# One block of a state space layer with experts on 8 cores: unit matrices in PSUM, more work on GpSimd, new orders

**Trace summary.** One profiled execution on the slowest core, in us unless ns is written; L12 is line 12 of the kernel. 1 busy time (PEld: TensorE's weight loads), 2 busy tenths in 40 slices (PEclk: granted clock), 3 DMA queues, 4 the chain that ended last, 5 costly groups with the idle time before them and its releaser, 6 DMA issues.

```text
span 94.9 us, 1421 instructions; the slowest of 8 cores (91.9 to 94.9 us)
## 1 busy us (share of the span) xinstructions
PE 84.7 (89%) x487; PEld 65.6 (69%) x487; DVE 60.4 (64%) x142; ACT 41.8 (44%) x101; POOL 16.2 (17%) x19
## 2 busy tenths in 40 slices
PE   3989999249999989999999967999999999999880
PEld 1337988148899956977986845686789987445770
DVE  2451489995084679999999999999961220030321
ACT  3321468500799799951022999603304041305200
POOL 0050000050005022005005005432800202600000
PEclk9999999966999999999999999999999999999999
DMA  1979998997109738999999999999800000000001
GB/s 24 275 153 275 354 311 299 327 350 307 33 0 314 181 98 213 257 408 444 318 286 292 340 373 361 286 314 359 376 17 0 0 0 0 0 0 0 7 0 55
DMA packets 5766, 19.00 MB, mean 200 GB/s; under 512 B 448, under 2 KB 3456, under 8 KB 4736
## 3 DMA queue, kind: packets, MB, share of 16 engines
q1 hardware_dynamic: 5472, 18.67, 61.8%
q10 hardware_dynamic: 288, 0.25, 0.8%
HBM read 18.75 MB, written 0.16 MB: 199 GB/s over the span
## 4 chain that ended last, share of the span: by engine, by line
PE 40%; DMA 36%; SPq 12%; ACT 7%; issue 2%; DVE 1%; DVEq 0%
DMA wo_sb<-in_wo 18%; DMA wx_sb<-in_wx 17%; PE bank L849 7%; PE bank L832 6%; PE bank L809 6%; PE bank L749 5%; SPq L247 5%; PE bank L712 4%; PE bank L865 4%; ACT wo_sb L548 3%; ACT xsT L539 2%; SPq L251 2%; PE bank L787 2%; PE bank L822 2%; DMA decay_rows<-warm 2%
## 5 line engine op out<-in xcount | busy, mean ns | idle before, releaser
L280 DVE SCALAR_TENSOR_TENSOR acc<-bank,pack_b,acc 128x255 f32<-128x255 f32 (+2 forms) x42 | 17.9, 472 | 10.0 <-ACT acc L513 5.6
L712 PE MATMUL bank<-xrT,wx_sb 128*128 128x256 f32 x68 | 17.5, 408 | 3.3 <-DMA wx_sb<-in_wx 3.1
L712 PEld LDWEIGHTS bank<-xrT,wx_sb 128*128 128x128 f32 x68 | 13.4, 206 | 5.6 <-issue 3.2
L749 PE MATMUL bank<-wgu_sb,xr 128*128 128x352 f32 x40 | 12.9, 466 | 1.5 <-ACT wx_sb L534 1.5
L749 PEld LDWEIGHTS bank<-wgu_sb,xr 128*128 128x128 f32 x40 | 7.2, 190 | 5.1 <-ACT wx_sb L534 1.8
L513 ACT ACTIVATE acc<-bank,pack_b 128x256 f32<-128x256 f32 x16 | 8.4, 556 | 3.3 <-PE bank L712 3.3
L297 DVE TENSOR_TENSOR_SCAN m<-m,eye 128x512 f32<-128x512 f32 x8 | 9.3, 1204 | 0.0
L658 POOL TENSOR_TENSOR cp<-cp,xsT 128x512 f32<-128x512 f32 x4 | 5.1, 1274 | 21.9 <-DVE cp L334 21.9
L652 POOL TENSOR_TENSOR acc<-acc,last_tap 128x506 f32<-128x506 f32 x3 | 3.8, 1258 | 26.3 <-DVE acc L280 26.3
L809 PE MATMUL bank<-wo_sb,cp 128*128 128x256 f32 x32 | 8.0, 388 | 0.0
L738 PE MATMUL bank<-xrT,wz_sb 128*128 128x128 f32 x64 | 7.9, 277 | 0.0
(11 more groups left out here) (118 smaller groups left out, 121.8 us busy)
## 6 DMA issues: line engine op xcount, KB each, us to landing
wgu_sb<-in_wgu SPq DMA_DIRECT2D x5, 704.0 KB, 17.5
wz_sb<-in_wz SPq DMA_DIRECT2D x1, 2048.0 KB, 14.5
m<-decay_rows SPq DMA_DIRECT2D x2, 1024.0 KB, 10.8
wo_sb<-in_wo SPq DMA_DIRECT2D x1, 2048.0 KB, 16.9
mi_sb<-in_mi SPq DMA_DIRECT2D x2, 1024.0 KB, 28.6
wd_sb<-in_wd SPq DMA_DIRECT2D x1, 1792.0 KB, 24.4
wx_sb<-in_wx SPq DMA_DIRECT2D x3, 512.0 KB, 15.4
cp<-decay_rows SPq DMA_DIRECT2D x2, 512.0 KB, 12.1
```

The source lines that it names most:

```text
L280: ins = dve.scalar_tensor_tensor(a, pb[:, jj * SEQ:jj * SEQ + SEQ - s], conv_w[:, tile, TAPS - 1 - s:TAPS - s], a, ALU.mult, ALU.add)
L712: ins = pe.matmul(pb[:, jj * SEQ:jj * SEQ + SEQ], w[:, k, jj * P:jj * P + P], xrT[:, k, :], start=(k == 0), stop=(k == KH - 1))
L749: ins = pe.matmul(pb[:, 0:BLK], xnT[:, k, :], w[:, gu, k, :], start=(k == 0), stop=(k == KH - 1))
```

**Timings so far.**

| | before |
|---|---|
| median of 3 runs | 97.35 us (96.91 to 101.79) |
| the profiled execution: its time | 96.82 us |
| its span, slowest core | 94.9 us (cores 91.9 to 94.9) |
| TensorE matmul busy | 84.7 us (89%), 487 matmuls |
| TensorE weight load busy | 65.6 us (69%) |
| VectorE busy | 60.4 us (64%) |
| ScalarE busy | 41.8 us (44%) |
| GpSimd busy | 16.2 us (17%), 19 instructions |
| moved by DMA | 19.00 MB, mean 200 GB/s |

**Task.**

```python
def mamba2(xn, ...):                       # 256 features, 32 heads of 64, 64 states, 4 taps
    xz = xn @ in_proj_w.T                  # z (2048), xBC (2176), dt (32)
    xc = silu(causal_conv(xBC) + conv_b)   # x_conv, B, C
    dt = softplus(dt_proj + dt_bias); A = -exp(A_log)
    h  = exp(A * dt_t) * h + dt_t * x_t * B_t         # scan over time
    y  = h . C_t + D * x_t
    y  = rmsnorm(y * silu(z), mnorm_w)
    return y @ out_proj_w.T
h = mamba2(rmsnorm(xn, ln1_w)); x1 = xn + h
gate, up = rmsnorm(x1, ln2_w) @ mlp_in_w.T            # 1024 each
s = x1 + (silu(gate) * up) @ mlp_out_w.T
g = silu(shared_expert(xn) + sum over the top 2 of 8 experts)   # 176 wide, shared 352
out = x + s * g                                       # x: 4 x 256 x 256, f32, xn = layernorm(x)
```

**Modification.** The last taps of units 3, 5 and 7, so far VectorE's, join those of 2, 4 and 6 on GpSimd. The multiplication of `m` by B.C, and the gating of three of the four quads, go to GpSimd. The four unit matrices that the scans add are copied to a PSUM bank, which stays theirs. `wz` is loaded in two halves, behind the last two chunks of `wx`. The decays are stored by two transfers of ScalarE's queue, the second with the heads regrouped so that the broadcast to `cp` reads whole rows of 8 KB. The program orders of ScalarE, VectorE, GpSimd and TensorE and the order of the PSUM fills are new; the bodies of VectorE's and ScalarE's steps became functions with the same instructions.

```diff
-LAST_TAP_UNITS = (2, 4, 6)
+LAST_TAP_UNITS = (2, 3, 4, 5, 6, 7)
...
-        s2 = sb("s2", [P, 2, P])
+        s_own = sb("s_own", [P, P])
+        s_pre = sb("s_pre", [P, P])
         x_state = sb("x_state", [P, DIN])
         xdt = sb("xdt", [P, DIN])
         m = sb("m", [P, GROUPS, 4, P])
-        eye4 = sb("eye4", [P, 4 * P])
...
+        def gate(eng, q):
+            await_read(eng, ("y", q))
+            await_read(eng, ("z", q))
+            made(eng.tensor_tensor(g[:, q, :], g[:, q, :], sz[:, q, :], ALU.mult), "g_ready" if q < QUADS - 1 else "last_g_ready")
...
-                if n == 2:
-                    sp.dma_start(wz_sb[:], wz).then_inc(loaded_wz, 16)
-            for n in range(2):
-                sp.dma_start(wgu_sb[:, n, :], wgu[:, n]).then_inc(loaded_gu[n], 16)
-
-            reached(sp, "decay_t_ready")
-            sp.dma_start(decay_rows.rearrange("s h t -> h s t"), decay_t).then_inc(decays_out, 16)
-            sp.wait_ge(decays_out, 16)
-            by_pair = decay_rows[1].rearrange("(j a) t -> a j t", a=2)
+                if n >= len(WX_CHUNKS) - 2:
+                    half = n - len(WX_CHUNKS) + 2
+                    cols = slice(half * DIN // 2, (half + 1) * DIN // 2)
+                    sp.dma_start(wz_sb[:, :, cols], wz[:, :, cols]).then_inc(loaded_wz[half], 16)
+            sp.dma_start(wgu_sb[:, 0, :], wgu[:, 0]).then_inc(loaded_gu[0], 16)
+
+            sp.wait_ge(decays_out, 2 * 16)
             for n in range(2):
                 heads = slice(n * HEADS // 2, (n + 1) * HEADS // 2)
                 sp.dma_start(m[:, n * GROUPS // 2:(n + 1) * GROUPS // 2, :, :].rearrange("p d h t -> p (d h t)"),
                              decay_rows[0, heads, :].rearrange("h t -> (h t)").partition_broadcast(P)).then_inc(decays_in[n], 16)
                 if n == 0:
                     for a in range(2):
-                        sp.dma_start(cp[HD * a:HD * a + HD, :, :], by_pair[a].partition_broadcast(HD)).then_inc(carried_in, 16)
+                        heads = slice(a * HEADS // 2, (a + 1) * HEADS // 2)
+                        sp.dma_start(cp[HD * a:HD * a + HD, :, :].rearrange("p j t -> p (j t)"),
+                                     decay_rows[1, heads, :].rearrange("h t -> (h t)").partition_broadcast(HD)).then_inc(carried_in, 16)
+                    sp.dma_start(wgu_sb[:, 1, :], wgu[:, 1]).then_inc(loaded_gu[1], 16)
...
+                    await_full(dve, "eye")
                 place = m[:, d, :, :].rearrange("p h t -> p (h t)")
-                made(dve.tensor_tensor_scan(place, place, eye4[:], 0.0, ALU.mult, ALU.add), "scanned")
-
-            def weigh_decays(d):
-                reached(dve, "scanned", d + 1)
-                await_read(dve, "sb")
-                made(dve.tensor_tensor(m[:, d, :, :], m[:, d, :, :], s2[:, 0, :].unsqueeze(1).to_broadcast([P, 4, P]), ALU.mult),
-                     "m_ready")
...
+                if q == QUADS - 1:
+                    gate(dve, q)
...
+            def decays():
+                pb = await_full(act, "cum")
+                reached(act, "first_zeroed")
+                made(act.activation(decay_t.rearrange("h s t -> h (s t)")[:, 1:2 * P], pb[0:HEADS, P + 1:3 * P], ACT.Exp), "decay_t_ready")
+                reached(act, "decay_t_ready")
+                act.dma_start(decay_rows[0], decay_t[:, 0, :]).then_inc(decays_out, 16)
+
+                act.dma_start(decay_rows[1].rearrange("(a j) t -> j a t", a=2), decay_t[:, 1, :]).then_inc(decays_out, 16)
+                is_free(act.activation(carry[:], pb[:, 0:HEADS], ACT.Exp), "cum")
+
+            def place_bc():
+                pb = await_full(act, "sb")
+                made(act.activation(s_own[:], pb[:, 0:P], ACT.Copy), "sb_ready")
+                is_free(act.activation(s_pre[:], pb[:, P:2 * P], ACT.Copy), "sb")
+
+            def place_eye():
+
+                pb = await_free(act, "eye")
+                act.wait_ge(loaded_a, 16)
+                is_full(act.activation(pb[:, :].rearrange("p (h t) -> p h t", h=4), ident.unsqueeze(1).to_broadcast([P, 4, P]), ACT.Copy), "eye")
...
+            def weigh_decays(d):
+                reached(pool, "scanned", d + 1)
+                reached(pool, "sb_ready")
+                made(pool.tensor_tensor(m[:, d, :, :], m[:, d, :, :], s_own[:].unsqueeze(1).to_broadcast([P, 4, P]), ALU.mult),
+                     "m_ready")
...
+            add_last_tap(2)
+            add_last_tap(3)
+            add_last_tap(4)
+            add_last_tap(5)
+            weigh_decays(0)
+            add_last_tap(6)
+            weigh_decays(1)
+            add_last_tap(7)
+            weigh_decays(2)
+            weigh_decays(3)
+            weigh_decays(4)
...
             open_clock_gate(WARM[1])
             for k in range(KH):
                 await_read(pe, ("xr", k))
+            transpose_xn()
+            project_dt()
+            route()
             project_x(0)
-            project_dt()
             project_x(1)
+            project_x(2)
             project_x("bc")
-            transpose_xn()
-            project_x(2)
             project_x(3)
-            route()
-            project_x(4)
             cumulate()
             gate_z(0)
+            project_x(4)
+            project_x(6)
+            transpose_x(0)
             project_x(5)
             gate_z(1)
-            project_x(6)
-            transpose_x(0)
             project_x(7)
             match_bc()
...
             transpose_x1()
+            hidden_t(2)
             hidden_t(3)
+            mlp_in(0, 0, ("mg", 0))
+            mlp_in(1, 0, ("mg", 1))
+            mlp_in(0, 1, ("mu", 0))
+            mlp_in(1, 1, ("mu", 1))
+            mlp_hidden_t(0)
             experts_down(range(7, FT))
-            mlp_in(0, 0, ("mg", 0))
-            mlp_in(0, 1, ("mu", 0))
-            mlp_in(1, 0, ("mg", 1))
-            mlp_hidden_t(0)
+            mlp_hidden_t(2)
             mlp_hidden_t(1)
-            mlp_in(1, 1, ("mu", 1))
             mlp_down(0)
+            mlp_hidden_t(3)
             mlp_down(1)
-            mlp_hidden_t(2)
-            mlp_hidden_t(3)
             mlp_down(2)
             mlp_down(3)
```

More of the change, by code:

```diff
@@ L174, in build @@
         loaded_gu = [sem(f"loaded_gu{n}") for n in range(NBLK)]
-        loaded_wz, loaded_wd, loaded_wo = sem("loaded_wz"), sem("loaded_wd"), sem("loaded_wo")
+        loaded_wz = [sem(f"loaded_wz{n}") for n in range(2)]
+        loaded_wd, loaded_wo = sem("loaded_wd"), sem("loaded_wo")
         loaded_mi, loaded_mo = [sem(f"loaded_mi{n}") for n in range(MBLK)], sem("loaded_mo")
@@ L353, in _ @@
[L353 to L361, removed]
@@ L395, in _ @@
[L395 to L405, removed]
-            reached(dve, "route_step", 1)
@@ new lines, in sigmoid_sum, with sigmoid, best, best_index @@
+            def sigmoid_sum():
+                await_read(dve, "gate")
+                made(dve.tensor_scalar(score[:], score[:], 1.0, None, ALU.add), "route_step")
+            def sigmoid():
+                reached(dve, "route_step", 1)
+                made(dve.reciprocal(score[:], score[:]), "route_step")
+            def best():
+                reached(dve, "route_step", 2)
+                made(dve.max(top[:], score[:]), "route_step")
+            def best_index():
+                reached(dve, "route_step", 3)
+                made(dve.max_index(top_i[:], top[:], score[:]), "route_step")
+                made(dve.tensor_scalar(wsum[:], top[:, 0:1], top[:, 1:2], 1e-20, ALU.add, ALU.add), "route_step")
@@ new lines, in both_masks, with expert_weights, scale_last_out @@
+            def both_masks():
+                reached(dve, "route_step", 9)
+                made(dve.tensor_tensor(wsc[:], mask0[:], mask1[:], ALU.add), "route_step")
+            def expert_weights():
+                reached(dve, "route_step", 10)
+                made(dve.tensor_scalar(comb[:], wsc[:], wnorm[:, 0:1], ROUTED_SCALE, ALU.mult, ALU.mult), "comb_ready")
+            def scale_last_out():
+                dve.wait_ge(loaded_wo, 16)
+                dve.wait_ge(loaded_c, 16)
+                for j in range(CT - 4, CT):
+                    ins = dve.tensor_scalar(wo_sb[:, j, :], wo_sb[:, j, :], small["mnorm"][:, j:j + 1], None, ALU.mult)
+                made(ins, "last_wo_scaled")
@@ L493, in _, with result @@
                          "mh_ready")
-            await_read(dve, "down")
-            reached(dve, "xg_step", 2)
-            for half in range(2):
+            def result(half):
+                await_read(dve, "down")
+                reached(dve, "xg_step", 2)
                 cols = slice(half * P, half * P + P)
@@ L502, in _ @@
                 made(dve.tensor_tensor(out_sb[:, cols], out_sb[:, cols], xg[:, cols], ALU.add), "out_ready")
+            normalise()
+            place_xr()
+            bias_dt()
+            sigmoid_sum()
+            negate_dt()
+            add_one()
+            sigmoid()
+            best()
+            rounding()
+            best_index()
```

(87 more changed lines are left out.)

432 lines of the change are left out of this document (213 added, 219 removed), and 3 rows, old and new, of the table FILL_ORDER.

**Forecast.** TensorE was taken to bound the kernel. From 97.0 us, savings of 6.1 us (3.1 + 1.5 for units 4 and 5, 1.5 for ScalarE's transfer) less 1.0 us given back: 97.0 - 6.1 + 1.0 = 91.9 us, range 89.5 to 95.5.

**After the run.** Run time went down by 1.7%.

The kernel after took 95.92 us, the median of 10 executions (94.78 to 97.69), against 97.33 us for 10 of the kernel before. The ratio is 0.983, with a 95% interval of 0.977 to 0.988: faster by 1.7%, clear of noise; whether it is more than 2% stays open. The ratios leave out the executions with one die more than 1% behind the other at a lower clock, or more than 1.5% above the fastest of their kernel, while the medians and ranges have them all. The profiled execution of after took 95.01 us (before: 96.82 us), with a span of 92.9 us (before: 94.9 us).

A forecast was written before the change was run, and what follows sets the result against it.

The forecast's parts named there:

- The wait for the weights of x units 4 and 5 and the slow clock behind it: TensorE idle from 17.1 to 20.21 us, then unit 4's group at 3.41 instead of 1.89 us; both go, 3.1 + 1.5 us.
- The 1.5 us wait for ScalarE near 57.6 us: TensorE waits 1.53 us at 57.56 us for a gate block's transfer behind the scaling of `wo`; counted as gone.
- Only 1.0 us would be given back: New short TensorE waits: at the start, dt and gate ahead of unit 0; at the end, after transposing `x1`; 1.0 us.
- The decays leave earlier, so most of the hole in the transfers closes: Transfers near 24 to 28 us: earlier decays close most of the hole, so `wo` and what waits for it come sooner.
- The weighings on GpSimd count for nothing: Eight weighings moved to GpSimd free VectorE of four pairs of 1.27 us or more; nothing counted, VectorE does not bound.
- The rival: Mid-kernel, two TensorE pauses of 3 us, each with 1.5 us of slow clock; ends near 101 us; chance of slower 0.05.

**Why the prediction was too low.**

The prediction said 91.9 us (89.5 to 95.5) from 97.0 us; measured were 95.92 us against 97.33 us. The direction was right; of the 5.1 us that were forecast 1.4 us came.

**The wait for the weights of x units 4 and 5 and the slow clock behind it (3.1 + 1.5 us) would go. Right, but it did not set the time.** In the kernel after TensorE has no wait for these weights on any core, and units 4 and 6 take 1.8 us each where unit 4 took 3.4 us. Yet with `wz` put back ahead of these weights alone, which brought waits of 0.5 to 2.9 us back on five cores, the kernel took 0.973 of before, no worse than the change's own 0.983 (the two were not timed side by side).

**The 1.5 us wait for ScalarE near 57.6 us would go, because `wo` comes sooner. It went, mostly for another reason; this is luck.** It stood behind two rounds of scaling `wo`. In the new order the third gate block is multiplied at 42.5 us instead of 49.2 us and transferred at 44.5 us instead of 57.1 us, ahead of all scaling, which starts at 49.0 us. `wo` did land sooner, at 47.6 us instead of 51.5 us.

On the core that was argued on, core 0, the span fell from 94.9 to 88.9 us, 6.0 us.

**The main cause.** The time is that of the slowest of eight cores. All the pauses that were forecast to go did go, but in each recorded execution of the change some core ended 4 to 8 us behind the fastest, by losses in new places, and the span of the slowest core fell by 2.0 us only in the profiled executions. In the profiled execution the slowest core ends 4.0 us behind the fastest, by a late clock at the start: on core 1 the first 36 unit matmuls took 11.05 us instead of 8.02 us. In the eleven other executions of the change recorded with it the slowest core had a mean granted clock of 0.982 (six times) or 0.964 (five times), and the traces of the change and its variants, told below, show what goes with 0.982: a wait of 2 to 3 us in the middle that the old pauses used to hide, with half speed behind it.

**Only 1.0 us would be given back, for short waits at the start and the end. This is the step that failed.** Against a forecast of 91.9 us it was too small by about 4 us. The forecast read one core and took it for the kernel. The time is that of the slowest of eight, and this term was larger and different on the others:

- **A late clock.** On three of the eight cores the new start cost about 5 us. The change puts the three small groups (transpose of xn, dt, gate) ahead of the large x units, right behind the warm-up matmuls. On cores 1, 3 and 4 TensorE then stayed at half speed until about 17.2 us (an x unit matmul every 0.44 us, then every 0.22 us) and had done the first five x units at 22.1 or 22.2 us instead of 16.9 to 17.6 us. They ended at 92.7 to 92.9 us; core 0, at full speed and with one wait of 1.2 us, at 88.9 us. This sets the end of the profiled execution. With two more warm-up matmuls no core of 32 started late, against 8 of 32 with ten (on the one chip that had 16 of each, 0 against 5). With the x units back ahead of the small groups, a core that was just as slow in the transposes was at full speed by 11.3 us.
- **New waits.** On the early cores TensorE, now without its old pauses, catches up with the loads. It waits 1.1 to 1.6 us for `wz` on four cores, up to 2.3 us for the second expert block, and up to 1.3 us for a bank; these cores end at up to 91.8 us. This second limit is nearly as high as the first. With the late start mended alone, by two more warm-up matmuls, the kernel took 0.985 of before, no better than the change's own 0.983, since one core then waited 3.0 us for that expert block and lost 1.7 us more to the clock behind it. With the second expert block loaded earlier as well the ratio was 0.970, and the next wait, for the decays, stood at up to 3.0 us. Neither was timed beside the change, so how much was gained stays open.

The eleven other executions left no trace, only the span and mean clock of each core. Of the traced cores of the change and its variants with the same start and the clock otherwise at full, eight had a mean of 0.979 to 0.982. Each of them had waited 1.9 to 3.3 us for an expert block or a bank between 33 and 41 us and then lost 1.2 to 1.8 us to half speed, and none had started late. A mean of 0.963 was seen twice, once behind such a wait and once on a core with a late start. So the new waits, with the lower clock behind them, set the end of this kernel more often than the late clock of its profile does.

A third loss came on some chips only. On another chip the change took 99.7 us against 96.72 us of before: its granted clock fell to 0.81 on six cores from about 60 us on. The forecast had no term for it.

**The decays leave earlier, so most of the hole in the transfers closes. Wrong in the main.** On core 0 they are stored 6 us earlier (18.6 us instead of 24.6 us), but behind the backlog of the weight loads. The store that had landed in 1.5 us took about 5 us, the broadcast left 2 us earlier (24.1 us instead of 26.2 us), and the hole became shallower, 94 and 232 GB/s in two slices instead of 33 and 0. On the late cores the decays leave at 23.1 us or later, and the hole stayed, at 29 and 4 GB/s on core 1. SyncE's queue issues in order, so the second expert block waited with it. The Trainium skill, page "DMA: Bandwidth & Descriptors", section "Queues, rings and completion order", states that SyncE's and ScalarE's queues use the same 16 transfer engines, and that the increment which reports a transfer lands only after every earlier write of that engine, across its queues. By it a queue of its own does not give a store engines of its own, and its report waits for the writes in flight ahead of it; the trace agrees, with about 5 us beside the loads against 1.6 or 1.7 us on the late cores, whose stores met no loads.

**The weighings on GpSimd count for nothing, as VectorE does not bound. Nothing speaks against it.** VectorE's busy time fell by 7.1 us with the weighings, taps and gating that left it; no run isolates what that was worth. **The rival (the chain scan, weighing on GpSimd, heads makes TensorE pause, 101 us)** did not come: on none of the eight cores has TensorE a wait that GpSimd ended. What made TensorE pause was VectorE's own scan, which waited 2.85 us for the decays on core 2 and so freed a bank late, 1.3 us of waiting for TensorE.

The Trainium skill, page "TensorE: Matmul & The Clock Gate", Part 1, bears on the late clock: the throttled level is the default and activity releases it, and the moment varies from run to run. The trace agrees: the same program has cores at full speed in the transposes, at 6.7 us, and others that reach it at about 17.2 us. The same part puts the price of the start below 1% of a usual kernel; here it was about 5 us of 93 on the cores that set the time of the profiled execution, and the measurement decides.

**What to carry to other kernels.**

A saving read from one core is the saving of that core: before summing, look at what the other cores do in the same stretch, above all at the start, and ask what a core meets that has lost its pauses. A pause can hide a slow start or a late load for nothing; take it away, and each of them becomes the limit, and mending one only shows the next. A small store moved ahead in time but behind a long queue of loads arrives when the backlog lets it, and an in-order queue that waits for it holds back every load behind it.

**What the hardware showed that was not expected.**

- **Half speed while the clock row says 1.00.** The late cores of the change show a granted clock of 1.00 while an x unit matmul starts only every 0.44 us, until about 17.2 us. That the same matmul starts every 0.22 us right behind is the sign. Two other late cores, one of them with the kernel before and the small groups first, paused 1.3 or 2.1 us ahead of the transposes, and on these the fall to 0.50 behind the pause is in the row.
- **A busy TensorE can stay at the low level.** From 7.5 to 11 us the late cores have almost no idle time, and the small f32 groups (32 and 8 columns) run at half speed throughout: 1.75 us instead of 0.98. With a 256-column unit in the same place the level had risen by 11.3 us. The length of the pause ahead does not tell: cores 0 and 2 of the change paused 0.84 and 0.69 us and were early, cores 1, 3 and 4 paused 0.7 us and were late. How the chip decides was not measured.
- **A second, milder lowering at 0.81, on some chips.** The change and its mended form (twelve warm-ups, the second expert block loaded earlier, x weighed ahead of the first scan) ran at 0.81 from about 60 us on six to eight cores of one chip in their profiled executions; the mended form also did on another chip, on one die from about 39 to 54 and from about 61 to 75 us, on the other die for less. In the executions of the kernel before on those two chips no core has a mean below 0.96, and no other profiled execution has such a slice. The Trainium skill, page "TensorE: Matmul & The Clock Gate", Part 1, states that a peak-current limiter takes a whole die to 13/16 of the clock once three of its cores run dense matmuls. The level agrees (0.81). "A whole die" does not: two cores of a lowered die never ran at 0.81; one kept a mean of 1.000 and ended at 88.0 us. That the denser stream of matmuls is what trips it is argued from this alone and was not isolated. If it holds, part of any gain in density is taken back on such chips.
- **GpSimd slows one form of VectorE's work.** Scaling the last block of `wo` (four 128x256 tiles, SBUF to SBUF) took 2.77 us before, with GpSimd at work for most of it, and 4.82 us after, with GpSimd at work throughout. One tile took 0.34 us at the least and up to 1.36 us, about as long as one instruction of GpSimd beside it (1.27 to 1.34 us). The scans of after, whose unit matrix lies in PSUM, stayed at 1.21 us beside GpSimd.
